# Eight-batch mixture-of-experts kernel: modulation tanh on eight rows, blend weights in the spreading product, FFN in pairs, and small operations moved between engines

## The diff under test

- Modulation: TensorE first makes the eight pre-activations (new product over 96 rows, per group of batches), ScalarE takes tanh of a full and of a rounded copy of those small rows, GpSimd subtracts them into stacked rounded parts and rests, with rows of ones beside them. A second product spreads the rows to 128 partitions; its left side (`spread`, made at the start by VectorE, a TensorE transpose and eight ScalarE copies) carries the blend weights. VectorE multiplies the product by the gated input straight from PSUM, as a plain product.
- The traces come out weighted: GpSimd adds them (three additions of 512 columns and a last one of 256 per batch), the weighting operations are gone, and the temporal gate is one TensorE product in place of three.
- FFN: a PSUM bank holds the gelu half or the linear half of two chunks; ScalarE's gelu and VectorE's product take 512 columns at a time, and the expert's rounding and rest halves of the weights.
- Moved: h1's split, the x1 addition and the epsilon to GpSimd; the first column and the relu of the expert's gate from VectorE to ScalarE; beta is added batch by batch instead of at once.
- The lists of all engines have a new order. The last quarter of a batch's first FFN products and all its down products are now in the round after the other first products, and the language stage and the attention follow one round later (s-4 to s-6).

The diff, cut to its core (the reordered lists, the split and the rounding of the expert's weights, and set-up code are left out but for a sample):

```diff
+        def z_ps(i):
+            return pTail if i < 3 else h1_ps
+
+        def bank(n, i):
+
+            return pL[(n * NCH + i) % NB]
...
+            def split_hidden(i):
+
+                t = group_tokens(i)
+                n = t.stop - t.start
+                pool.wait_ge(h1_hi, i + 1)
+                pool.wait_ge(h1_act, i + 1)
+                if i:
+                    pool.wait_ge(z1_mm, i)
+                pool.tensor_tensor(h1s[:, 0:n], h1a[:, 0:n], h1l[:, 0:n].bitcast(F32), ALU.subtract).then_inc(h1_split, 1)
+
+            def split_small(i):
+
+                t = group_tokens(i)
+                n = t.stop - t.start
+                pool.wait_ge(z1_hi, i + 1)
+                pool.wait_ge(z1_act, i + 1)
+                pool.tensor_tensor(zs[:, t], z1a[:, 0:n], z1l[:, 0:n].bitcast(F32), ALU.subtract).then_inc(z1_split, 1)
...
-            def weigh(n, r):
-
-                if first(n) and r == 0:
-                    pool.wait_ge(blend_done, 2)
-                if r == 0 and not first(n):
-                    pool.wait_ge(gate_mm, n)
+            def gather(n, r):
+
+                if r == 1:
+                    if not first(n):
+                        pool.wait_ge(gate_mm, n)
+                    left = trace[:, 0:2]
+                else:
+                    pool.wait_ge(mix_done, n * MIXES + r - 1)
+                    left = mix[:]
                 pool.wait_ge(scan_done, n * RND + r + 1)
-                pool.tensor_tensor(mix[:, 2 * r:2 * r + 2], trace[:, 2 * r:2 * r + 2],
-                                   blend[:, 2 * r:2 * r + 2].unsqueeze(2).to_broadcast([P, 2, T]), ALU.mult).then_inc(mix_done, 1)
-
-            def gather(n, r):
-
-                pool.wait_ge(mix_done, n * MIXES + 2 * r)
-                pool.tensor_tensor(mix[:, 0:2], mix[:, 0:2], mix[:, 2 * r:2 * r + 2], ALU.add).then_inc(mix_done, 1)
+                pool.tensor_tensor(mix[:], left, trace[:, 2 * r:2 * r + 2], ALU.add).then_inc(mix_done, 1)
 
             def gather_last(n):
 
-                pool.wait_ge(mix_done, n * MIXES + 5)
+                pool.wait_ge(mix_done, n * MIXES + 3)
                 pool.tensor_tensor(mix[:, 0], mix[:, 0], mix[:, 1], ALU.add).then_inc(mix_done, 1)
 
+            def add_eps(n):
+
+                pool.wait_ge(var_done, (n + 1) * TC)
+                pool.tensor_scalar(vare[:], var[:], LN_EPS, None, ALU.add).then_inc(eps_done, 1)
...
-            def add_beta():
-
-                pool.wait_ge(ld_xtok, 16)
-                pool.wait_ge(ld_rows, 16)
-                pool.tensor_tensor(xb, xb, vec[:, V_BETA:V_BETA + E].unsqueeze(1).to_broadcast([P, B * TC, E]),
+            def add_beta(n):
+
+                if first(n):
+                    pool.wait_ge(ld_xtok, 16)
+                    pool.wait_ge(ld_rows, 16)
+                pool.tensor_tensor(at_batch(x_tok, n), at_batch(x_tok, n), vec[:, V_BETA:V_BETA + E].unsqueeze(1).to_broadcast([P, TC, E]),
                                    ALU.add).then_inc(xb_done, 1)
 
+            def add_x(n):
+
+                pool.wait_ge(norm_done, (n + 1) * TC)
+                pool.wait_ge(xb_done, n + 1)
+                pool.tensor_tensor(x1[:], x1[:], at_batch(x_tok, n), ALU.add).then_inc(x1_done, 1)
...
+            split_hidden(0)
+            split_hidden(1)
+            split_small(0)
             mask_table(0)
             mask_table(1)
-            split_shared()
             mask_table(2)
-            for s in range(9):
+            mask_table(3)
+            split_small(1)
+            split_hidden(2)
+            for s in range(10):
                 body(s)
...
-            def hidden_high(i):
+            def hidden_low_rows(i):
 
                 t = group_tokens(i)
-                act.wait_ge(h1_mm, i + 1)
-                act.activation(h1s[0:96, t], h1_ps[:, 0:t.stop - t.start], ACT.Gelu, bias=col(V_BN1, 96)).then_inc(h1_hi, 1)
-
-            def hidden_full(i):
-
-                t = group_tokens(i)
-                n = t.stop - t.start
                 act.wait_ge(h1_mm, i + 1)
                 if i:
                     act.wait_ge(h1_split, i)
-                act.activation(h1f[32:64, 0:n], h1_ps[32:64, 0:n], ACT.Gelu, bias=vec[32:64, V_BN1:V_BN1 + 1]).then_inc(h1_act, 1)
+                act.activation(h1l[:, 0:t.stop - t.start], h1_ps[:, 0:t.stop - t.start], ACT.Gelu, bias=col(V_BN1L), scale=col(V_LO1)).then_inc(h1_hi, 1)
+
+            def hidden_rows(i):
+
+                t = group_tokens(i)
+                act.wait_ge(h1_mm, i + 1)
+                if i:
+                    act.wait_ge(h1_split, i)
+                act.activation(h1a[:, 0:t.stop - t.start], h1_ps[:, 0:t.stop - t.start], ACT.Gelu, bias=col(V_BN1)).then_inc(h1_act, 1)
+
+            def small_low_rows(i):
+
+                t = group_tokens(i)
+                act.wait_ge(z1_mm, i + 1)
+                if i:
+                    act.wait_ge(z1_split, i)
+                else:
+                    act.wait_ge(halfb_done, 1)
+                act.activation(z1l[:, 0:t.stop - t.start], z_ps(i)[:, 0:t.stop - t.start], ACT.Tanh, bias=halfb[:, 4:5], scale=col(V_LO2)).then_inc(z1_hi, 1)
+
+            def small_rows(i):
+
+                t = group_tokens(i)
+                act.wait_ge(z1_mm, i + 1)
+                if i:
+                    act.wait_ge(z1_split, i)
+                else:
+                    act.wait_ge(halfb_done, 1)
+                act.activation(z1a[:, 0:t.stop - t.start], z_ps(i)[:, 0:t.stop - t.start], ACT.Tanh, bias=halfb[:, 3:4], scale=0.5).then_inc(z1_act, 1)
+
+            def spread_blend(d):
+
+                act.wait_ge(parts_mm, 1)
+                act.activation(spread[:, d], pPool[:, 0:P], ACT.Copy, scale=col(V_SEL + d)).then_inc(spread_done, 1)
+
+            def first_column(n):
+
+                act.wait_ge(down_mm, (n + 1) * NCH)
+                act.activation(col0[:].unsqueeze(2), pAcc[:, :, 0:1], ACT.Copy).then_inc(col0_done, 1)
+
+            def relu(n):
+
+                act.wait_ge(g0_mm, n + 1)
+                act.activation(grelu[:], g0_ps, ACT.Relu).then_inc(relu_done, 1)
...
-            def weigh_gate(i):
-
-                act.wait_ge(ld_gates, 16)
-                act.wait_ge(blend_done, 2)
-                act.activation(wtd[:, i], l0w[:, L0_TEMP:L0_TEMP + E], ACT.Copy, scale=blend[:, MIXED + i:MIXED + 1 + i]).then_inc(wtd_done, 1)
...
-            def chunk(n, k):
-
-                act.wait_ge(hid_mm, n * NCH + k + 1)
-                act.activation(gact[:, k % NB], pL[k % NB][:, 0], ACT.Gelu_apprx_tanh).then_inc(gelu_done, 1)
+            def chunk(n, j):
+
+                act.wait_ge(hid_mm, n * NCH + 2 * j + 1)
+                if n * PAIRS + j >= 2:
+                    act.wait_ge(hid_done, n * PAIRS + j - 1)
+                act.activation(gact[:, j % 2], bank(n, 2 * j)[:, :], ACT.Gelu_apprx_tanh).then_inc(gelu_done, 1)
...
-            def mods(n, r):
-
-                act.wait_ge(mod_mm, n * RND + r + 1)
-                act.activation(mod_ps(n, r), mod_ps(n, r), ACT.Tanh, scale=0.5).then_inc(mod_act, 1)
+                    act.wait_ge(hid_mm, (n - 1) * NCH + FC + 2 * h + 2)
...
-            def up(n, k):
-
-                if k == 0:
+            def up(n, i):
+
+                j, a = i // 2, i % 2
+                u = n * NCH + i
+                if i == 0:
                     pe.wait_ge(x1_lo, n + 1)
                     if first(n):
                         pe.wait_ge(swi_lo_done, 1)
-                if first(n) and k < 2:
-                    pe.wait_ge(lora_added, k + 1)
-                if first(n) and k == 2:
+                if u < 2:
+                    pe.wait_ge(lora_added, u + 1)
+                if u == 2:
                     pe.wait_ge(lang_weights, 1)
-                if k >= FC:
-                    pe.wait_ge(ew_lo, n * FC + k - FC + 1)
-                if not (first(n) and k < NB):
-                    pe.wait_ge(hid_done, last_user(n, k))
-                whi, wlo = (swi_hi, swi_lo) if k < FC else (ewi_hi, ewi_lo)
-                f = slice(k % FC * P, (k % FC + 1) * P)
-                for a in range(2):
-                    o = pL[k % NB][:, a]
+                if u >= NB:
+                    pe.wait_ge(hid_done if (u - NB) % 2 else gelu_done, (u - NB) // 2 + 1)
+                if j >= PAIRS // 2:
+                    pe.wait_ge(ew_lo, n * 2 + j - PAIRS // 2 + 1)
+                whi, wlo = (swi_hi, swi_lo) if j < PAIRS // 2 else (ewi_hi, ewi_lo)
+                for c in range(2):
+                    o = bank(n, i)[:, c]
+                    f = slice((2 * j + c) % FC * P, ((2 * j + c) % FC + 1) * P)
                     pe.matmul(o, whi[:, a, f], x1hi[:, tokens(n)], start=True, stop=False)
                     pe.matmul(o, whi[:, a, f], x1lo[:, tokens(n)], start=False, stop=False)
                     mm = pe.matmul(o, wlo[:, a, f], x1hi[:, tokens(n)], start=False, stop=True)
@@ -729,14 +810,14 @@
 
             def down(n, k):
 
```

(237 more changed lines are left out.)

616 lines of the change are left out of this document (263 added, 353 removed).

## The computation

```python
# stage 0, per batch
ctx = causal_ema(x, tau_ctx)
wg = sigmoid(concat([x, ctx]) @ Wg.T + bg); gated = x * wg
h1 = gelu(x @ Wn1.T + bn1, approximate=False)            # 32 columns
mod = 0.5 + sigmoid(h1 @ Wn2.T + bn2)                    # 8 columns
traces = [causal_ema(gated * mod[..., d], tau[d]) for d in range(8)]
temporal = einsum('dbtc,dc->btc', traces, softmax(blend, axis=0))
gate = sigmoid(temporal @ Wtemp.T + btemp)
soma = gelu(x @ Wsoma.T + bsoma, approximate=False)
x = x + layernorm((soma * gate) @ Wout.T) * gamma + beta
# stage 1: shared and chosen expert FFN, mixed by a gate of token 0
share = (gelu_tanh(x @ sWi0) * (x @ sWi1)) @ sWo
expert = (gelu_tanh(x @ Wi0[label]) * (x @ Wi1[label])) @ Wo[label]
w = softmax(relu(concat([expert[:, 0], share[:, 0]]) @ g0) @ g1)
x = x + expert * w0 + share * w1
# stage 2: low-rank language product and embedding; stage 3: masked additive attention pooling
x = x + (x @ A.T) @ B.T + emb
x = x + softmax(mask(tanh(x @ W1 + b1) @ v)) @ x / count
```

## Baseline

| | |
|---|---|
| time, median of 3 runs | 174.52 us (173.84 to 176.13) |
| the profiled execution's own time / its span | 174.43 us / 172.6 us |
| mean granted TensorE clock | 0.986 of full speed |
| busy: TensorE, VectorE, ScalarE, GpSimd | 156.7, 141.6, 114.3, 97.9 us (91, 82, 66, 57%) |
| modulation tanh, ScalarE L521, 128x512 | 24 of 32 (those in pHead), 587 ns each |
| hid product, VectorE L1221, 128x256 | 64, 409 ns each |
| blend product / addition, GpSimd L365 / L371, 128x512 | 24 at 1071 ns / 16 at 1275 ns |
| x1 rest, GpSimd L387, 128x256 | 8, 860 ns each |

### One profiled run, no edit

How to read it: one execution, slowest core, us unless ns; L and a number is a source line. 1 busy time by engine, 2 the same in 40 slices (tenths; PEclk the granted TensorE clock), 3 DMA queues, 4 the chain that set the end, 5 groups by cost and what they waited for, 6 DMA issues and landing times.

```text
span 172.6 us, 3371 instructions
## 1 busy us (share of the span) xinstructions
PE 156.7 (91%) x1014; PEld 137.7 (80%) x1014; DVE 141.6 (82%) x341; ACT 114.3 (66%) x290; POOL 97.9 (57%) x119
## 2 busy tenths in 40 slices
PE   4899782999799999999999999999999999999662
PEld 4676561778798998897889989997998999998542
DVE  0969999988899999998999989998999375465551
ACT  3297544367947566569858976896798479485550
POOL 4018995796697887779367755946694510700000
PEclk9999999699999999999999999999999999999998
DMA  4999000000210251062025203510531350331111
GB/s 130 288 329 332 11 4 0 2 0 2 70 53 4 61 159 61 4 184 101 0 61 164 91 2 80 205 32 0 152 133 30 75 210 30 99 97 40 61 50 43
DMA packets 10340, 14.89 MB, mean 86 GB/s; under 512 B 2114, under 2 KB 6082, under 8 KB 10322
## 3 DMA queue, kind: packets, MB, share of 16 engines
q1 hardware_dynamic: 10146, 14.48, 26.8%
q10 hardware_dynamic: 176, 0.20, 0.3%
HBM read 10.21 MB, written 1.05 MB: 65 GB/s over the span
## 4 chain that ended last, share of the span: by engine, by line
PE 72%; DVE 8%; issue 8%; DMA 4%; ACT 4%; SPq 2%; DVEq 0%; ACTq 0%
PE pAcc L743 16%; PE pL L725 8%; PE pL L726 8%; PE pL L727 8%; DMA swi<-in_swi 4%; PE pHead L802 4%; PE pPool L884 4%; PE pTail L816 3%; PE pAtt L857 3%; DVE trace L1184 2%; PE pL L682 2%; PE pPool L876 2%; PE pTail L813 2%; PE pTail L825 2%; PE pHead L781 2%
## 5 line engine op out<-in xcount | busy, mean ns | idle before, releaser
L507 ACT ACTIVATE gact<-pL 128x256 f32<-128x256 f32 x64 | 23.8, 384 | 14.8 <-PE pL L727 14.2
L1184 DVE TENSOR_TENSOR_SCAN trace<-alpha_t,pHead 128x512 f32<-128x512 f32 x24 | 29.2, 1216 | 0.4
L1221 DVE TENSOR_TENSOR hid<-gact,pL 128x256 f32<-128x256 f32 x64 | 24.9, 409 | 4.4 <-ACT gact L507 4.2
L365 POOL TENSOR_TENSOR mix<-trace,blend 128x512 f32<-128x512 f32 x24 | 25.7, 1071 | 2.7 <-DVE trace L1184 2.7
L356 POOL TENSOR_TENSOR ewi_lo<-ew,ewi_hi 128x256 fp32r<-128x256 f32 x32 | 22.9, 735 | 6.5 <-ACT ewi_hi L516 6.5
L371 POOL TENSOR_TENSOR mix<-mix 128x512 f32<-128x512 f32 x16 | 20.4, 1275 | 1.3
L725 PE MATMUL pL<-x1hi,swi_hi 128*128 128x256 f32 x64 | 19.8, 310 | 1.0 <-DVE hid L1221 1.0
L725 PE MATMUL pL<-x1hi,ewi_hi 128*128 128x256 f32 x64 | 19.9, 311 | 0.0
L387 POOL TENSOR_TENSOR x1lo<-x1T,x1hi 128x256 fp32r<-128x256 f32 x8 | 6.9, 860 | 22.2 <-ACT x1hi L576 22.2
L1169 DVE SCALAR_TENSOR_TENSOR pHead<-pHead,gated 128x512 f32<-128x512 f32 x24 | 16.8, 699 | 3.1 <-ACT pHead L521 2.5
L727 PE MATMUL pL<-x1hi,ewi_lo 128*128 128x256 f32 x64 | 18.1, 283 | 0.0
(11 more groups left out here) (136 smaller groups left out, 421.1 us busy)
## 6 DMA issues: line engine op xcount, KB each, us to landing
ew<-in_experts SPq DMA_DIRECT2D x8, 512.0 KB, 3.7
ewo<-in_experts SPq DMA_DIRECT2D x8, 256.0 KB, 3.4
mask<-masktab SPq DMA_DIRECT2D x8, 256.0 KB, 2.3
lang<-langtab SPq DMA_DIRECT2D x8, 160.0 KB, 3.0
out<-res SPq DMA_DIRECT2D x8, 128.0 KB, 1.8
xT<-in_xT SPq DMA_DIRECT2D x1, 512.0 KB, 6.6
swi<-in_swi SPq DMA_DIRECT2D x1, 512.0 KB, 7.4
xT<-in_xT SPq DMA_DIRECT2D x1, 384.0 KB, 5.4
```

The source lines that it names most:

```text
L365: pool.tensor_tensor(mix[:, 2 * r:2 * r + 2], trace[:, 2 * r:2 * r + 2], blend[:, 2 * r:2 * r + 2].unsqueeze(2).to_broadcast([P, 2, T]), A ...
L507: act.activation(gact[:, k % NB], pL[k % NB][:, 0], ACT.Gelu_apprx_tanh).then_inc(gelu_done, 1)
L1184: dve.tensor_tensor_scan(trace[:, two].rearrange(flat), alpha_t[:, two].rearrange(flat), mod_ps(n, r).rearrange(flat), 0.0, ALU.mult, ALU. ...
L1221: dve.tensor_tensor(hid[:, k], gact[:, k % NB], pL[k % NB][:, 1], ALU.mult).then_inc(hid_done, 1)
```

## Forecast, written ahead of the run

The prediction took TensorE to bound the middle rounds and VectorE's split beside GpSimd's beta addition to delay the start: 174.5 - 6.5 (fold pair) - 4 (start) + 3 (longer first modulation) + 1 (end) = 168.0 us, range 164.5 to 171.8.

## On the chip

The edit saved 6.4% of the run time.

The changed kernel takes 164.34 us (median of 4 runs, 163.43 to 167.2), the kernel before 175.32 (4 runs). The ratio is 0.9364, 95% interval 0.9256 to 0.9472: faster, by 11.0 us. The slowest of the four, 167.2 us, had a mean granted TensorE clock of 0.978 of full speed, the other three 0.997 to 1.0.

What follows compares the result with a forecast made beforehand.

Steps and rivals of the forecast that it cites:

- the start: Before the first x1: beta by batch and the moved split save about 4 us, a longer first modulation costs 3.
- The middle: Full rounds: the 0.86 us fold pair leaves TensorE in some 7.5 of eight batches, 6.5 us less.
- the end: Behind the last FFN product: the pipeline's extra round leaves more attention work there, about 1 us more.
- The step that TensorE sets the time, so that a round gains what leaves TensorE: Middle rounds: 16.06 and 16.02 us of matmul fill 16.07 and 16.03, so removing the 0.86 us pair shortens each round.
- the same matmuls: FFN in pairs on TensorE: its matmuls stay the same, so no gain was counted there.
- about 4 us from beta and the split: Start: adding beta by batch and splitting on GpSimd removes VectorE's 4.50 us split beside the long addition, about 4 us less.
- 3 us for a longer row to the first modulation: Start: second small product, two tanh, GpSimd subtraction and blend copies delay the first modulation, an estimated 3 us more.
- Neither becomes the limit: New rounds of about 15.2 us: ScalarE loses four 587 ns tanh, GpSimd trades weighting products for additions; neither sets the time.

## Review

### Why the forecast of 168.0 us missed, and what made the kernel 11 us faster

The forecast was 6.5 us less (168.0 us, 164.5 to 171.8); the kernel took 164.34 us, 11.0 us below the 175.32 of before and just under the range. The step that failed most is the start: the forecast made it 1 us shorter in all, and it became 3.3 us shorter. The start reaches to the turning of the first batch's x1, the output of stage 0. The middle, from there to the first product of the last batch's expert gate, gave 7.9 us where 6.5 were forecast; the end behind it cost 0.8 where 1 was.

**Main cause.** A full round of the software pipeline fell from about 16.05 to 15.0 us, and the start became 3.3 us shorter. In the round, TensorE's list lost the two products that folded weighted traces into the temporal gate, 0.86 us a batch. Put back into the new kernel, they cost 5.4 us (169.7). Taken out of the old kernel alone, they gave only 0.5% (174.7 us): the round stayed at 16.04. What held the old round beside TensorE's work is a loop through one PSUM bank: spreading product, tanh, multiplication and scan, 3.1 us, before TensorE may write the next spreading product. The old list had 2.8 us of other products to fill that time; the fold pair was part of the filling, and without it TensorE waited 0.7 us a round for the scan. The changed kernel takes the tanh out of the loop and lays the lists anew. TensorE's spreading products in one of its rounds, from the timeline:

```profile
88.93 0.48 PE L902 MATMUL pHead<-zs,spread 80*128 80x256 f32 x2
...
92.33 0.59 PE L902 MATMUL pHead<-zs,spread 80*128 80x256 f32 x2
...
95.11 0.59 PE L902 MATMUL pHead<-zs,spread 80*128 80x256 f32 x2
...
98.19 0.48 PE L902 MATMUL pHead<-zs,spread 80*128 80x256 f32 x2
```

They stand 3.4, 2.8 and 3.1 us apart, none shows a wait for a scan, and a step without tanh is product, multiplication and scan, 0.48 + 0.70 + 1.22 us. TensorE then sets the round, with VectorE close behind.

**The step that TensorE sets the time, so that a round gains what leaves TensorE.** Right in the changed kernel, wrong as a reading of the old one. The old rounds hold 16.06 us of matmul in 16.07 and 16.02 in 16.03, and a full engine was taken for the only limit. Without the fold pair TensorE was busy 15.32 us of a round that still took 16.04. Without the tanh pass alone the old kernel took 173.5 us, without tanh and pair 171.3, each time with rounds of 15.9 us. That the forecast came near the gain of the rounds is in part luck: the change removed the pair, took the tanh out of the loop and reordered the lists, and the forecast counted on the first alone.

**The size of the middle.** The forecast was 6.5 us; from the first x1 to the last batch's expert gate the kernel gained 7.9. Seven fold pairs lie in this stretch, 6.0 us of work. With two such products put back into each gate of the changed kernel the stretch takes 118.67 us, between its 113.10 and the old 121.04. So the pair is 5.6 us, and 2.4 us came off by other means, which the forecast put at nothing ("the same matmuls"). Part of this is only moved: 4 records of transposed weights and 2 of scores now come behind the mark at the end, and 5 warm-up records before the mark at the start, about 1.3 us by their spacing, an estimate. Of the rest the full rounds show some: with the pair put back, a round of the changed kernel takes 15.78 us with 114 product records, where the old one took 16.03 with 114. Whether the order of the products or the spreading product's fewer rows (80 in place of 98) does that was not separated.

**The start: about 4 us from beta and the split, against 3 us for a longer row to the first modulation.** This term of the forecast was mis-sized by the most: net -1 was forecast, -3.3 measured. The first 4 us are shown: beta added by batch in the old kernel alone gave 3.7 us (172.05 us, ratio 0.9778), and the split fell from 4.50 to 0.71 us. The longer row costs 2.2 us, not 3: the first multiplication starts at 14.94 us where it was 12.77. What the forecast left out is that VectorE's list sets the start: from the first multiplication to the first x1 it has little idle time. So its other splits (0.42 and 1.22 us in the old trace), which went to GpSimd, count there in full, and so do its waits for tanh, 0.24 + 0.32 + 0.23 + 0.62 us; without the tanh pass the old kernel turned the first x1 1.5 us earlier. Against them a context scan now stalls for 1.5 us beside a GpSimd operation. As an estimate from these figures, 3.8 + 1.6 + 1.4 - 2.2 - 1.5 makes 3.1 of the 3.3 us.

**The clock, which the forecast left out.** In the old trace TensorE stood still for 3.43 us before the first y, and then its granted clock fell to 0.50, the lower level of 1.2 GHz. There the product of soma took 1.92 us, at the full clock of 2.4 GHz it took 1.02. The clock on the old kernel's page, in slices of 4.3 us, and the two products in its timeline:

```profile
PEclk9999999699999999999999999999999999999998
```

```profile
32.36 1.92 PE L772 MATMUL pAtt<-xT,l0w 128*128 128x512 f32 x2
...
36.30 1.02 PE L772 MATMUL pAtt<-xT,l0w 128*128 128x512 f32 x2
```

The changed kernel has no such wait at its start (0.8 us for y) and no such fall: its mean granted clock is 0.998 where the old one's is 0.986. What this gave is not separated from the terms above, as the last two waits for tanh (0.23 + 0.62 us) lie in and behind the slow stretch. With a mean granted clock of 0.997 or more the old kernel took 173.8 to 174.3 us and the changed one 163.4 to 164.8, so about 10 of the 11 us do not come from the clock, an estimate.

**VectorE's lighter list and ScalarE's saved tanh, which the forecast counted only as room ("Neither becomes the limit").** Taking x1's addition, the epsilon, the column and the relu off VectorE made the old kernel slower (177.6 us, ratio 1.018), and with the fold pair gone as well it stood at 175.5. In the old order the moves gain nothing by themselves. VectorE stayed below the new round, but by little: forecast at about 14 us, it was busy for 14.7 of 14.9. And the tanh was no mere load on ScalarE, busy 12.8 of 16 us: it stood in the loop. A plain ScalarE pass put back there took the changed kernel to 185.7 us, in part because it stood behind a table load of 1.28 us.

**What stays open.** How much of the round's fall is the shorter step, and how much VectorE's lighter list or the new order, is not separated: the old lists without tanh and pair stay at 15.94 us, and a reordered old kernel was not tried. Nor was the FFN in pairs alone. If beta by batch (3.7 us) and tanh and pair left out (4.3 us) add up, which was not shown, some 3 us of the 11 are left for order, pairs and moves.

### What to carry to other kernels

Two engines with full lists, or one full engine and a loop through a single buffer, can have the same round by tuning; then the work that leaves one of them may have been the filling of the other's wait. Before pricing a removed operation, follow the loop through the buffer it stands beside, add its durations, and compare with the work that the full engine has in between. At a start where one engine hardly idles, every operation and every wait in its list counts. And look at the granted clock before reading a small ratio: a longer wait at the start can lower it and hide a gain.

### What the runs showed of the hardware

VectorE's operations with both inputs in SBUF stood still beside a long GpSimd operation. The split of 512 columns took 4.50 us beside GpSimd's addition of 2,048 columns and ended 0.54 us after it; beside one of 256 columns it took 0.71 and again ended 0.54 us after it. In the changed kernel the same fell on the context scan, 2.20 us where it takes 0.67 elsewhere: it ended 0.55 us after the split of the shared weights on GpSimd (29.20 to 31.54 us). Multiplications with one input in PSUM kept to 0.67 to 0.70 us. The Trainium skill, page "SBUF — State Buffer", section "Who interferes with whom", says that a VectorE instruction with two SBUF inputs contends with a GpSimd instruction that reads SBUF, and that issue order decides who blocks. The traces agree, in both kernels: GpSimd began first and VectorE waited. Moving work to GpSimd did not end this, as the scan shows; cutting the addition of beta into pieces took the 4.50 us down to 0.71.

TensorE's granted clock had two levels in these traces, 1.00 (2.4 GHz) and 0.50 (1.2 GHz). In the old kernel it fell to the lower one after TensorE had stood still for 3.43 us (0.57 from 31 to 32 us, 0.50 from 32 to 34), and without the fold pair already within a stop of 4.19 us, for longer (0.71 from 28 to 30 us, 0.50 from 30 to 35). A float32 product of 512 columns took 1.92 us at the lower level and 1.02 at the upper. One run of the old kernel without tanh and pair, at a mean granted clock of 0.571, took 248.2 us where its others, at 0.977 to 0.99, took 170.7 to 171.4.
